# Four of 416 edge tiles fetched row by row through register addresses by SyncE, not by GpSimd's indirect gather

**Profiler page.** How to read it: one execution, slowest core, us unless ns; L and a number is a source line. 1 busy time by engine, 2 the same in 40 slices (tenths; PEclk the granted TensorE clock), 3 DMA queues, 4 the chain that set the end, 5 groups by cost and what they waited for, 6 DMA issues and landing times. The chain is left out here.

```text
span 583.5 us, 11084 instructions
## 1 busy us (share of the span) xinstructions
PE 505.7 (87%) x3004; PEld 423.3 (73%) x3004; DVE 418.4 (72%) x1066; ACT 252.4 (43%) x604; POOL 419.2 (72%) x441
## 2 busy tenths in 40 slices
PE   7988998888888888988888888888888888888595
PEld 7777777777777777777777777777777777776595
DVE  4597777777777777777777777777777777777467
ACT  4633444444444444444444444444444444444314
POOL 9587777777777777777777777777777777777212
PEclk9978999999999999999999999999999999999859
DMA  9822222222222222222222222222222222222103
GB/s 296 299 61 66 71 70 70 68 70 72 68 70 72 68 71 72 68 70 70 68 70 71 67 70 71 68 70 72 69 69 71 69 69 72 69 68 64 31 4 140
DMA packets 28200, 46.55 MB, mean 80 GB/s; under 512 B 8098, under 2 KB 18978, under 8 KB 28042
## 3 DMA queue, kind: packets, MB, share of 16 engines
q0 software_dynamic: 19968, 34.11, 23.4%
q1 hardware_dynamic: 7204, 10.68, 5.6%
q10 hardware_dynamic: 1008, 1.54, 0.8%
HBM read 42.20 MB, written 4.10 MB: 79 GB/s over the span
## 5 line engine op out<-in xcount | busy, mean ns | idle before, releaser
L545 POOL DMA_INDIRECT y<-l_table,idx x416 | 398.6, 958 | 130.5 <-issue 126.4
L574 PE MATMUL s_ps<-mark,prod 128*128 128x40 f32 (+1 forms) x1664 | 235.4, 299 | 62.7 <-DVE prod L688 44.1
L574 PEld LDWEIGHTS s_ps<-mark,prod 128*128 128x128 f32 x1664 | 211.4, 193 | 90.8 <-issue 52.0
L628 ACT ACTIVATE ye<-y,attr 128x160 f32<-128x160 f32 x416 | 175.8, 425 | 206.8 <-DMA y<-l_table,idx 206.7
L565 PEld LDWEIGHTS w_ps<-w,h 100*128 100x128 f32 x832 | 143.4, 192 | 53.0 <-issue 52.2
L565 PE MATMUL w_ps<-w,h 100*128 100x192 f32 x832 | 154.5, 328 | 0.0
L666 DVE TENSOR_TENSOR y1e<-y,attr 128x384 f32<-128x384 f32 (+1 forms) x105 | 58.3, 555 | 122.0 <-ACT ye L628 122.0
L556 PE MATMUL h_ps<-basis,w 128*100 128x512 f32 x208 | 107.9, 602 | 0.7 <-DVE xres L364 0.7
L619 ACT ACTIVATE h<-h_ps 100x512 f32<-100x512 f32 x104 | 62.1, 597 | 88.4 <-PE h_ps L556 88.4
L657 DVE TENSOR_TENSOR mark<-mark,attr 128x480 f32<-128x480 f32 x104 | 69.0, 663 | 15.2 <-DVE mark L653 14.9
L671 DVE TENSOR_REDUCE dot<-y1e 128x128 f32<-128x384 f32 (+1 forms) x105 | 61.9, 589 | 3.6
(11 more groups left out here) (66 smaller groups left out, 121.2 us busy)
## 6 DMA issues: line engine op xcount, KB each, us to landing
y<-l_table,idx POOLq DMA_INDIRECT x416, 2.6
xin<-xr SPq DMA_DIRECT2D x1, 2000.0 KB, 11.6
basis<-basis_t SPq DMA_DIRECT2D x100, 20.0 KB
l_table<-l_sb SPq DMA_DIRECT2D x6, 320.0 KB, 4.4
xq<-xt ACTq DMA_DIRECT2D x3, 320.0 KB, 5.0
xq<-xt SPq DMA_DIRECT2D x3, 320.0 KB, 6.0
attr<-attr_in SPq DMA_DIRECT2D x1, 768.0 KB, 5.8
normed_out<-xin SPq DMA_DIRECT2D x1, 720.0 KB, 3.1
```

The costliest lines, as they stand in the source:

```text
L545: pool.indirect_dma_start(y[:, s, t, :], None, table, bass.IndirectOffsetOnAxis(ap=idx[:, i * TILES + t:i * TILES + t + 1], axis=0)).then_ ...
L574: mm = pe.matmul(s_ps[:, b, plane * WIN:(plane + n) * WIN], prod[:, b, t, col:col + P], mark[:, b, t, 0:n, :].rearrange("p k w -> p (k w)" ...
L628: act.activation(ye[:, b, t, :], y[:, s, t, :], ACT.Copy, scale=attr[:, bass.ds(i * A_GROUP + t, 1)]).then_inc(ye_ready, 1)
```

**Timings so far.**

| what | value |
|---|---|
| median of 3 runs | 587.51 us (582.51 to 587.87) |
| profiled execution | 586.0 us, its span 583.5 us |
| granted clock of TensorE, mean | 0.974 |
| TensorE busy (matmul) | 505.7 us, 87% |
| TensorE busy (weight load) | 423.3 us, 73% |
| VectorE busy | 418.4 us, 72% |
| GpSimd busy | 419.2 us, 72% |
| ScalarE busy | 252.4 us, 43% |
| DMA queue of the gathers | 19968 packets, 34.11 MB |

**Computes.**

```python
l0, l1 = fctp(x0, x1, a, W_l1_0, W_l1_1)             # 64 scalars and 32 vectors per node
w = relu(edge_length_embedded @ W_fc1 * c1) * gain @ W_fc2 * c2   # per edge, 192 numbers
y0, y1 = l0[edge_src], l1[edge_src]                  # the gather: one row of 160 floats per edge
m0 = w0 * y0 * e0
m1 = (w1 * y0)[:, :, None] * e1[:, None, :]
m2 = (w2 * e0)[:, :, None] * y1
m3 = w3 * einsum('eud,ed->eu', y1, e1) * INV_SQRT3
s0..s3 = segment_sum(m0..m3, edge_dst) * inv
out = concat(si0 + 0.5 * o0(s0, s3), si1 + 0.5 * o1(s1, s2))
return layernorm(x + out)
```

**Modification.** The last tile of the groups 26, 50, 74 and 98 is no longer gathered by GpSimd. For each of them SyncE fetches 128 rows, six per group over 22 groups: it loads the row's number from SBUF into a register and issues a DMA of one row (640 bytes) of `table` at that address into one partition of `row_y`. Then it copies `row_y` into the tile's place in `y` with one DMA (SBUF to SBUF). ScalarE waits for that copy where it waited for the gather. In the first pass, the loops of SyncE and ScalarE over the groups are written out instead of run as hardware loops, and SyncE waits for the stores of `table` before it begins with the group loads. The host gives the row numbers of the four tiles as one more input.

```diff
--- before.py
+++ after.py
@@ -85,6 +85,12 @@
 A_FIRST = 8 * A_GROUP
 
 
+BY_ROWS = list(range(26, 100, 24))
+ROW_TILE = TILES - 1
+ROWS_STEP = 6
+ROW_STEPS = -(-P // ROWS_STEP)
+
+
 ADDED = [(0, 7), (7, 13), (13, 19), (19, BLOCKS)]
 
 
@@ -107,7 +113,7 @@
 EPS = 1e-5
 
 
-def gnn(nc, xt, xr, w_in_d, src, dst, attr_in_d, basis_t, out):
+def gnn(nc, xt, xr, w_in_d, src, src_rows, dst, attr_in_d, basis_t, out):
     ctx = ExitStack()
     with ctx:
         def sb(name, shape, dt=F32):
@@ -128,11 +134,14 @@
         sums = sb("sums", [P, PLANES, NPAD])
         idx = sb("idx", [P, GROUPS * TILES], I32)
         basis = sb("basis", [P, SLOTS, GROUP])
+        row_idx = sb("row_idx", [1, len(BY_ROWS) * P], I32)
+        row_y = sb("row_y", [P, 2, FEAT])
 
         with ExitStack() as edge_ctx:
             bufs = edge_buffers(nc, edge_ctx)
             args = (basis_t, table, w, attr, rel, base_i, iota, sums, idx, basis, bufs)
-            first_pass(nc, xt, xr, w_in_d, src, dst, attr_in_d, xq, xres, xin, base_b, passes_i, args)
+            rows = (src_rows, row_idx, row_y)
+            first_pass(nc, xt, xr, w_in_d, src, rows, dst, attr_in_d, xq, xres, xin, base_b, passes_i, args)
 
             passes = nc.values_load(passes_i[0:1, 0:1], min_val=1, max_val=PASSES)
             with nc.If(passes >= 2):
@@ -144,7 +153,7 @@
         finish(nc, w, w[:, W_A:W_SA], xin, xres, sums, out)
 
 
-def first_pass(nc, xt, xr, w_in_d, src, dst, attr_in_d, xq, xres, xin, base_b, passes_i, args):
+def first_pass(nc, xt, xr, w_in_d, src, rows, dst, attr_in_d, xq, xres, xin, base_b, passes_i, args):
     basis_t, table, w, attr, rel, base_i, iota, sums, idx, basis, bufs = args
     h_ps, w_ps, s_ps = (bufs[k] for k in ("h_ps", "w_ps", "s_ps"))
     with ExitStack() as ctx:
@@ -184,6 +193,7 @@
         x_in = [sem(f"x_in{c}") for c in range(QUADS)]
         dst_in = sem("dst_in")
         idx_in = sem("idx_in")
+        row_idx_in = sem("row_idx_in")
         basis_first_in = sem("basis_first_in")
         attr_first_in = sem("attr_first_in")
         attr_rest_in = sem("attr_rest_in")
@@ -206,7 +216,7 @@
         spread = sem("spread")
         x_added = sem("x_added")
 
-        edges = edge_pass(nc, ctx, "first", 0, True, args)
+        edges = edge_pass(nc, ctx, "first", 0, True, rows, args)
 
         def blocks_of(k):
             return k * QUAD, min(QUAD, BLOCKS - k * QUAD)
@@ -223,20 +233,24 @@
             for c in (1, 3, 5, 6):
                 load_x(c)
             sp.dma_start(idx[:], src).then_inc(idx_in, 16)
+            src_rows, row_idx, _ = rows
+            sp.dma_start(row_idx[:], src_rows).then_inc(row_idx_in, 16)
             sp.wait_ge(basis_zero, 1)
             sp.dma_start(basis[0:N_BASIS].rearrange("k s e -> k (s e)"),
                          basis_t[:, 0:SLOTS * GROUP]).then_inc(basis_first_in, 16)
 
-            rows = table.rearrange("(b p) f -> p b f", p=P)
+            to = table.rearrange("(b p) f -> p b f", p=P)
             for k in range(QUADS):
                 first, n = blocks_of(k)
                 sp.wait_ge(most_read, k + 1)
                 sp.wait_ge(rest_read, k + 1)
-                sp.dma_start(rows[:, first:first + n, :], l_sb[:, first:first + n, :]).then_inc(l_stored, 16)
+                sp.dma_start(to[:, first:first + n, :], l_sb[:, first:first + n, :]).then_inc(l_stored, 16)
 
             sp.dma_start(attr[:, A_FIRST:], attr_in_d[:, A_FIRST:]).then_inc(attr_rest_in, 16)
             sp.dma_start(w[:, W_OA:W_ALL], w_in_d[:, W_OA:W_ALL]).then_inc(out_w_in, 16)
             sp.dma_start(xin[:].rearrange("p b f -> p (b f)"), xr).then_inc(res_in, 16)
+            sp.wait_ge(row_idx_in, 16)
+            sp.wait_ge(l_stored, 16 * QUADS)
             edges.sync(sp)
 
         @block.scalar
@@ -423,7 +437,7 @@
 
 def more_pass(nc, done, args):
     with ExitStack() as ctx:
-        edges = edge_pass(nc, ctx, "more", done, False, args)
+        edges = edge_pass(nc, ctx, "more", done, False, None, args)
         block = ctx.enter_context(nc.Block())
 
         @block.sync
@@ -489,7 +503,7 @@
         self.sync, self.gpsimd, self.tensor, self.scalar, self.vector = sync, gpsimd, tensor, scalar, vector
 
 
-def edge_pass(nc, ctx, name, done, loaded, args):
+def edge_pass(nc, ctx, name, done, loaded, rows, args):
     basis_t, table, w, attr, rel, base_i, iota, sums, idx, basis, bufs = args
     y, ye, h, y1e, dot, prod, mark = (bufs[k] for k in ("y", "ye", "h", "y1e", "dot", "prod", "mark"))
     h_ps, w_ps, s_ps = (bufs[k] for k in ("h_ps", "w_ps", "s_ps"))
@@ -500,6 +514,8 @@
     basis_in = [sem(f"basis_in{s}") for s in range(SLOTS)]
     y_in = [[sem(f"y_in{s}_{t}") for t in range(TILES)] for s in range(SLOTS)]
     gather_turn = sem("gather_turn")
+    row_placed = [sem(f"row_placed{k}") for k in range(2)]
+    row_in = [sem(f"row_in{k}") for k in range(2)]
     h_made = sem("h_made")
     h_ready = sem("h_ready")
     w_made = sem("w_made")
@@ -527,9 +543,36 @@
                 sp.wait_ge(h_made, n0 + i - SLOTS + 1)
             sp.dma_start(basis[0:N_BASIS, s, :], basis_t[:, bass.ds(i * GROUP, GROUP)]).then_inc(basis_in[s], 16)
 
-        if not loaded:
-            for s in range(SLOTS):
-                load(s, s, True)
+        def load_rows(k, first):
+
+            _, row_idx, row_y = rows
+            for p in range(first, min(first + ROWS_STEP, P)):
+                at = sp.value_load(row_idx[0:1, k * P + p:k * P + p + 1], min_val=0, max_val=NPAD - 1)
+                sp.dma_start(row_y[p:p + 1, k % 2, :], table[bass.ds(at, 1), :]).then_inc(row_in[k % 2], 16)
+
+        def place_rows(k, i):
+
+            _, _, row_y = rows
+            sp.wait_ge(row_in[k % 2], (k // 2 + 1) * P * 16)
+            sp.wait_ge(prod_ready, (i - SLOTS + 1) * STEPS)
+            sp.dma_start(y[:, i % SLOTS, ROW_TILE, :], row_y[:, k % 2, :]).then_inc(row_placed[k % 2], 16)
+
+        if loaded:
+            for i in range(SLOTS, GROUPS + SLOTS):
+                if i < GROUPS:
+                    load(i, i % SLOTS, False)
+                for k, g in enumerate(BY_ROWS):
+                    step = i - (g + 2 - ROW_STEPS)
+                    if step == 0 and k >= 2:
+                        sp.wait_ge(row_placed[k % 2], k // 2 * 16)
+                    if 0 <= step < ROW_STEPS:
+                        load_rows(k, step * ROWS_STEP)
+                    if i == g + 3:
+                        place_rows(k, g)
+            return
+
+        for s in range(SLOTS):
+            load(s, s, True)
         with sp.Fori(SLOTS, TURNS_END, SLOTS) as first:
             for s in range(SLOTS):
                 load(first + s, s, False)
@@ -542,6 +585,8 @@
             if not loaded:
                 pool.sem_inc(gather_turn, 1)
             for t in range(TILES):
+                if loaded and i in BY_ROWS and t == ROW_TILE:
+                    continue
                 pool.indirect_dma_start(
                     y[:, s, t, :], None, table,
                     bass.IndirectOffsetOnAxis(ap=idx[:, i * TILES + t:i * TILES + t + 1], axis=0)).then_inc(y_in[s][t], 16)
@@ -624,7 +669,13 @@
             if not first:
                 act.wait_ge(prod_ready, (n0 + i - 1) * STEPS)
             for t in range(TILES):
-                act.wait_ge(y_in[s][t], (n0 + i - s) * (16 // SLOTS) + 16)
+                if loaded and t == ROW_TILE and i in BY_ROWS:
+                    k = BY_ROWS.index(i)
+                    act.wait_ge(row_placed[k % 2], (k // 2 + 1) * 16)
+                elif loaded and t == ROW_TILE:
+                    act.wait_ge(y_in[s][t], 16 * sum(g not in BY_ROWS for g in range(s, i + 1, SLOTS)))
+                else:
+                    act.wait_ge(y_in[s][t], (n0 + i - s) * (16 // SLOTS) + 16)
                 act.activation(ye[:, b, t, :], y[:, s, t, :], ACT.Copy,
                                scale=attr[:, bass.ds(i * A_GROUP + t, 1)]).then_inc(ye_ready, 1)
 
@@ -632,10 +683,15 @@
         for s in range(SLOTS):
             relu(s + 1, (s + 1) % 2, s == 0)
             scale_y(s, s, s % 2, s < 2)
-        with act.Fori(SLOTS, TURNS_END - SLOTS, SLOTS) as first:
-            for s in range(SLOTS):
-                relu(first + (s + 1), (s + 1) % 2, False)
-                scale_y(first + s, s, s % 2, False)
+        if loaded:
+            for i in range(SLOTS, GROUPS - SLOTS):
+                relu(i + 1, (i + 1) % 2, False)
+                scale_y(i, i % SLOTS, i % 2, False)
+        else:
+            with act.Fori(SLOTS, TURNS_END - SLOTS, SLOTS) as first:
+                for s in range(SLOTS):
+                    relu(first + (s + 1), (s + 1) % 2, False)
+                    scale_y(first + s, s, s % 2, False)
         for i in range(GROUPS - SLOTS, GROUPS):
             if i + 1 < GROUPS:
                 relu(i + 1, (i + 1) % 2, False)
@@ -948,6 +1004,7 @@
         "xr": np.ascontiguousarray(xp[:, order].reshape(BLOCKS, P, FEAT).transpose(1, 0, 2).reshape(P, -1)),
         "ww": ww,
```

(1 more changed line is left out.)

**Estimate beforehand.** The prediction took GpSimd's gathers to bound the kernel between 60 and 540 us, with SyncE just keeping up; 587.5 less 5.0 us for four gathers gave 582.5, rounded to 583 us, range 580 to 606.

**Effect.** New time over old: 1.3212, so slower.

The changed kernel takes 775.39 us (median of 4 runs, 772.97 to 777.81) against 587.5 us before: 1.3212 times as long, 95% interval 1.3129 to 1.3295. The profiled execution took 777.8 us, its span 775.5 us against 583.5 us. Ratios here compare the faster of two levels where the runs of one kernel fall apart: the kernel before, run again beside the experiments, took 579 to 588 us in 18 of 25 runs and 594 to 605 us in six, at a granted clock of 0.97 against 0.98, and nothing here shows why.

What follows compares the result with a forecast made beforehand.

Steps and rivals of the forecast that it cites:

- GpSimd bounds the edge stage before, at 5.01 us a group: Between 60 and 540 us: 384 gathers of 948 ns, 480.9 us in all, 1.25 us each, set the pace.
- Four gathers less give 5.0 us: GpSimd's stream: four gathers removed at 1.25 us each save 5.0 us, all on the path that sets the end.
- A row may cost SyncE 0.74 us: SyncE's wait for TensorE, 4.44 us a group over 100 basis loads, allows 0.74 us for each of six rows.
- A row costs no more than those 0.74 us: SyncE: issues at 0.53 us leave 0.21 us a row for register load and address; SyncE should just keep up.
- At worst a row costs 0.85 us and the kernel takes 640 us: SyncE: six rows exceed free time by 0.66 us, 88 groups wait, 58 us added; slower by over 1%: chance 0.38.
- ScalarE's written-out loop costs nothing, since ScalarE waits anyway: ScalarE's unrolled loop adds nothing to the sum, since ScalarE waits for gathers in every group.
- The copy from `row_y` comes two groups ahead of its reader: SyncE's copy from row_y into y is issued about two groups before the instruction that reads it.

**Why the prediction was wrong.**

The prediction was 583 us, with 580 to 606 as its range; the kernel took 775.4 us, against 587.5 us before.

The main cause: SyncE became the engine that sets the pace. A row costs it 1.24 us: 484 ns for the register load, 170 ns for the two operations behind it, 66 ns for the register work of the address, 268 ns for the issue, and 0.25 us between them. Six rows and a basis load repeat every 7.79 us, GpSimd's four gathers every 5.01 us, and TensorE ends up waiting 135.1 us for `basis`. With the register loads taken out and 512 transfers at fixed addresses left in, the kernel took 595.9 us. Over the whole stage: 24 groups around one tile took SyncE 170.6 us (28.0 to 198.6 us for the first), while 24 times 5.01 is 120.2 us; four times the difference is 201 us, in the size of the measured 188 us.

Step by step:

- *GpSimd bounds the edge stage before, at 5.01 us a group.* Right: TensorE and VectorE both waited on the gathers, and with the loops alone written out, where the gathers took 17.5 us more in all, the kernel took 15 us more.
- *Four gathers less give 5.0 us.* The price of a gather was right, but the gain is lost once SyncE is slower. Where SyncE kept up, the kernel with four tiles fetched from fixed rows took 595.9 us and the one with the written-out loops alone 602.9 us, 7.0 us apart. A gain of 5 us fits in there, but it is not shown apart from that of fewer long gathers (43 over 1.0 us in the profiled run, its quickest at 589.0 us, against 66). With one tile by rows, three rows a group, it took 601.2 us, 1.7 us less than with the loops alone.
- *A row may cost SyncE 0.74 us.* Right as a budget: SyncE waited 444.1 us over 100 basis loads, 4.44 us a group, a sixth of which is 0.74 us.
- *A row costs no more than those 0.74 us.* This is the step that failed: a row took 1.24 us. The prediction took 0.53 us for the issue, which was 0.27 us in truth, and left 0.21 us for the register load and its address, which came to 0.97 us with the gaps. It read the load's price from VectorE, where the instruction behind the load started without a gap. That shows only that VectorE was busy with earlier work while its sequencer loaded: the load ran from 317.1 us, during products that VectorE computed from 317.17 to 318.05 us. SyncE has no such work to hide it: it does nothing but issue. The view of VectorE's own line had the price: 304 ns for the load, 190 and 23 ns behind it. With the 286 ns issue of a basis load and its 46 and 29 ns of register work a row is 0.88 us, six and a basis load are about 5.6 us, over the 5.01 us. That estimate, from rows of before alone, says slower: the 88 groups that fetch rows, times 0.6 us, are 53 us, less the 5 us of the gathers.
- *At worst a row costs 0.85 us and the kernel takes 640 us.* This rival had the mechanism right, with too small a price. Measured, loads alone cost 0.61 us each, transfers at fixed addresses alone 0.30 us, and the two in turn 1.24 us: a load behind an issue took 484 ns, one without 267 ns. No row of before shows that.
- *ScalarE's written-out loop costs nothing, since ScalarE waits anyway.* Wrong, by 15 us where GpSimd sets the pace; in the changed kernel itself GpSimd has time to spare (it waits 193.9 us for a slot), so the long gathers are no visible part of the 188 us. With only that loop written out the kernel took 602.9 us. ScalarE, without the 46 ns of register work that the hardware loop gave each scaling, came to the last tile of a group about 0.1 us earlier, and this moved VectorE's product of `mark` and `attr` so that a gather started inside it and took up to 1.43 us in place of 0.95 us. With both loops written out, one more small copy on ScalarE moved it back: 587.4 us in place of 602.9 us, and 11 long gathers in place of 66. The slack of an engine says what it can lose, but not what moving it does to the instructions that lie against each other.
- *The copy from `row_y` comes two groups ahead of its reader.* Wrong as SyncE is late, though cheap: ScalarE waited for it four times, 6.9 us in all.

On the long gathers, the Trainium skill's page "SBUF — State Buffer", section "SBUF: two separate sides", says that VectorE and GpSimd share a pair of ports as an exclusive lock, and that an operation of VectorE with two inputs in SBUF takes it against an operation of GpSimd that reads SBUF. The traces agree in kind: the gather reads `idx`, and between 60 and 540 us (720 us in the changed kernel) every gather over 1.0 us started inside one of three operations of VectorE that have both inputs in SBUF: the mark from `iota` and `rel`, the product of `mark` and `attr`, and that of `y` and `attr`. With the loops alone these were 52 of the 86 gathers that started in one of the three, and none of the 284 others; in the changed kernel 65 of 99, and none of 278. A gather that started inside a product that reads PSUM or inside the reduction took 0.95 us. So the position against these operations costs the time, and that is shown; that it is a lock on ports is the page's account, and why 34 of the 86 were not long is open.

On register loads, the Trainium skill's page "Runtime: NRT & Kernel Launch", section "Instruction fetch mechanics", states some 200 ns a register for a load from HBM. These load from SBUF and took 267 ns by themselves and 484 ns behind an issue. An estimate by that page's figure makes a row about 0.28 us shorter, 0.96 us, and six would still not fit into the 5.01 us.

TensorE's granted clock had a mean of 0.80 between 60 and 720 us, so part of that stretch ran at the lower of its two levels (1.2 and 2.4 GHz); between 60 and 540 us before it was 1.00. In the changed kernel TensorE waited 62 times for `basis`, 135.1 us in all. The clock is not the cause: SyncE waited only 0.4 us for TensorE in that stretch.

**What to carry to other kernels.**

A sequencer with free time takes work only up to that time, and every instruction on it counts, register loads, register operations and assertions too: price them from the view of a line that has them, not from whether another engine shows a gap behind one. Before a program moves an address into a register per row, multiply the whole chain by the number of rows: 512 rows of 1.24 us are 635 us, more than the 444 us that SyncE had free in the whole kernel, so at that price no way of spreading them over the groups would have saved it. And in a loop where one engine sets the pace at a fixed period, a shift of 0.1 us on an engine with slack can cost more than the change is worth (15 us here); vary that offset by itself before a small result is believed.

**What the runs showed of the hardware.**

- A load of one number from SBUF into SyncE's register took 267 ns in a row of loads and 484 ns when a DMA issue came between them; VectorE's took 304 ns.
- The issue of a one-row transfer of 640 bytes took 0.27 us, of a basis load of 10 rows 0.29 us, and of 128-partition transfers 0.43 us and more. One-row transfers with fixed addresses followed each other every 0.30 us.
- A gather that started inside one of VectorE's operations with both inputs in SBUF took up to 1.43 us in place of 0.95 us, but not in every case (52 of 86 were over 1.0 us with the loops alone). One that started 0.02 to 0.04 us ahead of it took 0.95 us, and so did those that started inside VectorE's products that read PSUM.
